# A graph network's attention pass: every fourth row gather adds into zeroed memory instead of writing

### What does this kernel compute?

```python
# first of four layers; the others are graph sums and mixtures of experts
src, trg = concat(edge_index, self loops)
h_prime = (x @ W + b).reshape(n, 8, 32)              # n = 3125 nodes
h_src = jnp.sum(h_prime * a_src, axis=2)
h_trg = jnp.sum(h_prime * a_trg, axis=2)
e = leaky_relu(h_src[src] + h_trg[trg])              # 50000 edges + loops
exp_e = jnp.exp(e - jnp.max(e))
alpha = exp_e / (segment_sum(exp_e, trg)[trg] + 1e-10)
msg = h_prime[src] * alpha[:, :, None]
out = segment_sum(msg, trg)
```

### What does the change do?

The last gather of every lot (chunk numbers 3, 7, 11, ...) is made with an add instead of a plain write. Ahead of it GpSimd sets the slot's 128 x 264 float32 to zero and waits for its own semaphore. The other three gathers of a lot stay as they are, and so does the row-sum pass that uses the same helper.

```diff
-    def gathers(pool, table, rows, ring, free, beside=None):
+    def gathers(pool, table, rows, ring, free, beside=None, adding=lambda n: False):
+        cleared = 0
         for n in range(NCH):
             j = n % ring
             if n >= ring and n % ER == 0:
                 pool.wait_ge(free.sem, free.at(n - ring + ER))
+            if adding(n):
+                cleared += 1
+                nc.gpsimd.memset(rows[:, j, :], 0.0).then_inc(g.pool_step.sem, 1)
+                pool.wait_ge(g.pool_step.sem, g.pool_step.at(cleared))
             nc.gpsimd.indirect_dma_start(out=rows[:, j, :], out_offset=None, in_=table,
-                                         in_offset=bass.IndirectOffsetOnAxis(ap=src_i[:, n:n + 1], axis=0)).then_inc(gath[j].sem, 16)
+                                         in_offset=bass.IndirectOffsetOnAxis(ap=src_i[:, n:n + 1], axis=0),
+                                         compute_op=ALU.add if adding(n) else ALU.bypass).then_inc(gath[j].sem, 16)
...
+    def last_of_lot(n):
+        return n % ER == ER - 1
+
-    def gathers_passed(ring):
+    def gathers_passed(ring, cleared=0):
+        g.pool_step.passed(cleared)
...
-                    gathers(pool, t_att, rows, R, g.msg_done)
+                    gathers(pool, t_att, rows, R, g.msg_done, adding=last_of_lot)
...
-        gathers_passed(AL * ER)
+        gathers_passed(AL * ER, NCH // ER)
```

### Where does the old version spend its time?

One profiled execution on the slowest core, in us unless ns is written; L12 is line 12 of the kernel. 1 busy time (PEld: TensorE's weight loads), 2 busy tenths in 40 slices (PEclk: granted clock), 3 DMA queues, 4 the chain that ended last, 5 costly groups with the idle time before them and its releaser, 6 DMA issues. The chain is left out here.

```text
span 3867.7 us, 60067 instructions
## 1 busy us (share of the span) xinstructions
PE 3141.7 (81%) x17249; PEld 2565.9 (66%) x17249; DVE 2106.6 (54%) x5995; ACT 1561.4 (40%) x4195; POOL 2336.8 (60%) x2298
## 2 busy tenths in 40 slices
PE   4787777469788887668369999978899999996896
PEld 3676766336455454557369999954588788776795
DVE  5888888734555554522401111264577777777423
ACT  4666676223332332322212222121466666665331
POOL 2766775667777777667644343325478888770352
PEclk8666777579899999889679999988999999996898
DMA  7977775010488887256457787655799999992666
GB/s 225 299 197 189 208 212 149 1 28 17 160 283 284 275 284 259 60 173 209 137 182 246 232 254 231 195 151 168 225 263 271 262 272 263 264 261 63 205 212 206
DMA packets 491972, 780.96 MB, mean 202 GB/s; under 512 B 154329, under 2 KB 296994, under 8 KB 491394
## 3 DMA queue, kind: packets, MB, share of 16 engines
q1 hardware_dynamic: 359986, 501.76, 40.8%
q0 software_dynamic: 122608, 266.94, 27.7%
q10 hardware_dynamic: 9056, 8.43, 0.7%
HBM read 603.29 MB, written 173.59 MB: 201 GB/s over the span
## 5 line engine op out<-in xcount | busy, mean ns | idle before, releaser
L1772 POOL DMA_INDIRECT eg_early<-t_edge,src_i x312 | 488.0, 1564 | 151.3 <-issue 87.1
L881 POOL DMA_INDIRECT featT<-t_att,src_i x416 | 410.7, 987 | 179.9 <-issue 101.6
L289 POOL DMA_INDIRECT t_cells<-times_seen,cell x416 | 409.5, 984 | 173.3 <-issue 125.3
L881 POOL DMA_INDIRECT sum_rows<-t_row,src_i x416 | 395.4, 950 | 130.0 <-issue 117.6
L1088 PE MATMUL ps<-ag_hot,ag_msg 128*128 128x128 f32 x1664 | 388.4, 392 | 99.2 <-issue 88.3
L1820 PE MATMUL ps<-eg_w,eg_rT 128*128 128x256 f32 x1664 | 435.0, 384 | 0.0
L1088 PEld LDWEIGHTS ps<-ag_hot,ag_msg 128*128 128x128 f32 x1664 | 336.5, 282 | 131.3 <-issue 118.7
L1499 PE MATMUL ps<-cv_cells,cv_high 128*128 128x384 f32 (+2 forms) x1200 | 323.0, 350 | 84.0 <-DMA cv_cells<-t_cells 84.0
L1221 PEld LDWEIGHTS ps<-sum_hot,sum_rows 128*128 128x128 f32 x1664 | 217.5, 199 | 232.2 <-DMA sum_rows<-t_row,src_i 137.6
L1221 PE MATMUL ps<-sum_hot,sum_rows 128*128 128x128 f32 x1664 | 268.9, 302 | 82.3 <-DMA sum_rows<-t_row,src_i 81.4
L1820 PEld LDWEIGHTS ps<-eg_w,eg_rT 128*128 128x128 f32 x1664 | 285.5, 192 | 60.8 <-issue 39.4
(11 more groups left out here) (454 smaller groups left out, 6573.2 us busy)
## 6 DMA issues: line engine op xcount, KB each, us to landing
cv_cells<-t_cells SPq DMA_DIRECT2D x225, 384.0 KB, 3.7
t_pre<-sum_kept SPq DMA_DIRECT2D x156, 512.0 KB
eg_early<-t_pre SPq DMA_DIRECT2D x156, 512.0 KB, 7.5
t_cells<-zeros SPq DMA_DIRECT2D x21, 1664.0 KB, 8.0
cv_cells<-t_cells SPq DMA_DIRECT2D x75, 448.0 KB, 4.2
xn<-in_L_ffn_W SPq DMA_DIRECT2D x57, 512.0 KB, 3.9
xn<-in_L_ffn_expert_w SPq DMA_DIRECT2D x110, 256.0 KB, 3.5
ag_trow<-t_dst SPq DMA_DIRECT2D x87, 256.0 KB, 9.5
```

Of the source, the lines that this page charges most:

```text
L289: nc.gpsimd.indirect_dma_start(out=t_cells, out_offset=bass.IndirectOffsetOnAxis(ap=cell[:, c:c + 1], axis=0), in_=times_seen[:, c:c + 1], ...
L881: nc.gpsimd.indirect_dma_start(out=rows[:, j, :], out_offset=None, in_=table, in_offset=bass.IndirectOffsetOnAxis(ap=src_i[:, n:n + 1], ax ...
L1772: nc.gpsimd.indirect_dma_start(out=early[:, q % ES, n % 2, :], out_offset=None, in_=t_edge, in_offset=bass.IndirectOffsetOnAxis(ap=src_i[: ...
```

### How long did it take before?

| what | value |
|---|---|
| profiled execution, time | 3869.45 us |
| its span | 3867.7 us |
| first and last start of the attention pass's gathers | 72.5 and 654.1 us |
| gathers of the pass, GpSimd busy | 410.7 us in 416 gathers |
| idle before them | 179.9 us, 70.4 of them ended by VectorE's messages |
| from 272 to 372 us: busy VectorE, GpSimd, TensorE, ScalarE | 87.68, 65.25, 80.34, 66.31 us of 100 |
| from 472 to 572 us: the same | 82.45, 71.34, 78.63, 71.39 us of 100 |

### What did the forecast say?

GpSimd was to bound the attention pass: 104 lots of 6.2 us from 72.5 end at 717, moving the closing reduction from 687 to about 735, 48 us; less 3 for shorter rows, 3877 + 45 = 3922 us, range 3888 to 3950.

### Faster or slower?

The edit cost 1.2% of the run time.

The changed kernel takes 3921.4 us (median of 7 runs, 3912.12 to 3927.05) against 3876.0 us of the kernel before in the same comparison: 1.0115 times as long, 95% interval 1.0102 to 1.0129, that is 45 us more. Its profiled execution took 3918.78 us (span 3917.1).

A forecast was written before the change was run, and what follows sets the result against it.

The forecast's parts named there:

- The pace of the pass: Attention pass: VectorE sets the pace before at 5.36 us a lot; GpSimd, at 5.18, sets it after at 6.2.
- VectorE's lot: Mid-pass before the change: first gathers of neighbouring lots start 5.36 us apart, each having waited for VectorE's messages.
- the sort's steps: VectorE's sort work during the attention pass, claimed to vanish behind GpSimd's longer lot of 6.2 us.
- The price of adding: Last gather of each lot: adding costs about 0.57 us, from edge-stage gathers of 1564 ns against 993.
- The reserve of 3 us for shorter rows: Taken off the 48 us total because edge-stage rows are longer and adding to short ones may cost less.
- Zeroing and its wait: Added to each GpSimd lot: zeroing 128x264 about 0.32 us, semaphore wait and issue around it 0.15 us.
- The lot of 6.2 us: GpSimd's lot after the change: 5.18 + 0.57 + 0.32 + 0.15 us; 104 lots take 645 us.
- the base of 5.18: GpSimd's lot before the change: three gathers at 0.94 and one at 1.16 us, 0.30 us of issue between each.
- the last 12.6 us on VectorE: End of the attention pass: VectorE's time from the last scores to the closing reduction, 12.6 us.
- The work behind the pass: Everything after the closing reduction waits for it and shifts as a whole, by the pass's 48 us.
- The way to the other side: Attention pass: if adding costs nothing extra, GpSimd's lot is 5.65 us, kernel 3877 us; chance within 0.2%: 0.07.
- the ring's lead: GpSimd's lead of some lots in the attention pass, claimed to absorb a 5.65 us lot entirely.

### Why was the prediction right, and where its sum was off?

**The pace of the pass.** The prediction said that VectorE sets the pace before the change, at 5.36 us for a lot of four chunks, with GpSimd close behind at 5.18, and that the change hands the pace to GpSimd. The hand-over was right, and it is the main cause of the 45 us, with 32.7 of them: GpSimd's instructions for a lot became longer than VectorE's mean lot, and the gathered rows came late. In mid-pass the lot went to 5.96 us; over the whole pass, from the first gather's start at 73.3 us to the last one's at 702.55 and 103.75 lots between them, it was 6.07 us (5.61 before, 72.5 to 654.1). VectorE's closing reduction, which ends the pass, came at 719.74 us instead of 687.09, 32.7 us later. GpSimd's waits for VectorE fell from 70.0 to 4.3 us and VectorE's waits for gathered rows rose from 8.9 to 40.4. One trace of each kernel stands behind the 32.7: in three changed kernels whose time stayed within its interval of no change the reduction came at 688.1 to 689.0 us, so 1 to 2 us of it may be scatter.

**VectorE's lot.** The 5.36 us hold only for lots in which VectorE has no sort step to do. The rows of the instruction that opens its messages in each of the 104 lots, before and after the change, give the mean over the pass:

```profile
L1000 DVE TENSOR_TENSOR ag_narrow<-ag_msg,ag_narrow x104: 176/192/196, 86.8 to 679.5; 128x32 fp32r<-128x32 f32 x104
```

```profile
L1010 DVE TENSOR_TENSOR ag_narrow<-ag_msg,ag_narrow x104: 178/193/243, 90.4 to 712.2; 128x32 fp32r<-128x32 f32 x104
```

That is (679.5 - 86.8) / 103 = 5.75 us a lot before and (712.2 - 90.4) / 103 = 6.04 us after. In the sort's part of the pass a lot of VectorE's took 6.00 us already before the change:

```profile
202.10 0.19 DVE L1000 TENSOR_TENSOR ag_narrow<-ag_msg,ag_narrow 128x32 fp32r<-128x32 f32 x1
...
208.10 0.18 DVE L1000 TENSOR_TENSOR ag_narrow<-ag_msg,ag_narrow 128x32 fp32r<-128x32 f32 x1
```

The prediction let the sort's steps vanish behind a longer lot of GpSimd's. In fact the two lots are nearly equal there, and little was lost. The sort's first and last steps, before and after:

```profile
L251 DVE TENSOR_TENSOR stage<-stage x81: 279/287/429, 110.6 to 374.5; 128x128 f32<-128x128 f32 x72, 128x256 f32<-128x256 f32 x9
```

```profile
L251 DVE TENSOR_TENSOR stage<-stage x81: 283/285/421, 115.5 to 384.6; 128x128 f32<-128x128 f32 x72, 128x256 f32<-128x256 f32 x9
```

So 4.9 us were lost ahead of the sort, 5.2 beside it, and the other 22.6 behind it, where VectorE's lots were shorter than GpSimd's. Priced by means, (6.07 - 5.75) x 104 is 33 us.

That it is GpSimd's time, and not what the adding transfers do in memory, was shown by a kernel with no adding gather in the pass, whose slot was zeroed in 18 pieces of 0.90 us together: lots of 6.02 us over the pass, closing reduction at 712.35 us, 3903.59 us in all against 3874.83 before. Neither half of the change explains the loss alone. With the zeroing kept and a plain write, the kernel took 3878.72 us against 3875.67, within its interval of no change. With the adding kept and zeroing in the first round of the ring only, it took 3893.47 us against 3875.67. With the whole change in every second lot only, it took 3886.17 us against 3875.67, and the pass ended 3.0 us late. GpSimd's own mean lot could grow up to VectorE's 5.75 us, by using up the lead that it had gained over the pass, and by these runs no further: at 5.76 us a lot the closing reduction was still at 688.95, at 5.86 it was at 698.85, at 6.07 at 719.74. So the two parts don't add up from zero: the zeroing alone hides under VectorE, the adding alone hides in part, and together they stand out.

**The price of adding.** Forecast as 0.57 us from the adding gathers of a later stage, 1564 ns against 993. Measured: 1.57 against 0.95 us, 0.62 more, although the rows here are half as long; the plain gather behind an adding one takes another 0.03. The reserve of 3 us for shorter rows had no ground. The Trainium skill, "DMA: Bandwidth & Descriptors", section "SWDGE vs HWDGE vs iDMA", says that an accumulating transfer can be issued only from GpSimd and that GpSimd's cores compute the descriptors in software. The trace agrees that the extra time is spent there, 0.62 us of GpSimd's instruction for each.

**Zeroing and its wait.** The zeroing was put at 0.32 us and took 0.34. The wait and the issue around it were put at 0.15 us more, and this term was mis-sized: zeroing starts with no gap behind the gather, the wait behind it is 0.27 us, and it takes the place of the 0.30 us of issue that stood there. So wait and issue cost nothing more than the issue did before.

**The lot of 6.2 us.** This step failed in size. Beside the 0.15 us, the base of 5.18 held a fourth gather of 1.16 us, stretched by 0.21 while VectorE formed its messages; the adding gathers in that place take 1.56 to 1.67 us in mid-pass and are stretched by 0.1 at most, so the 0.21 should not have been carried along. 5.18 - 0.21 + 0.62 + 0.34 + 0.03 - 0.03 = 5.93, and 5.96 was measured. The 0.13 us between 6.2 and the 6.07 of the whole pass are 14 us in 104 lots. Rows were also read 3.0 us behind the end of the last gather (704.13 to 707.15), not 5, and the first gather started 0.8 us later; the last 12.6 us on VectorE were exact. 735 - 14 - 2 + 0.8 = 719.8, and 719.7 was measured. So the pass lost 32.7 us and not 48.

**The work behind the pass.** The prediction let it shift as a whole, and here it missed in the other direction. In the profiled pair, 49.4 us apart, the pass accounts for 32.7 and the work behind it for 16.7. Of those 16.7 us, 9.3 had been lost by the start of the edge stage (first adding gather there at 2800.4 against 2758.4 us) and 7.4 after it. The second part is not told apart from scatter: the edge stage's adding gathers span 6.0 us more than before, and they span 3.4 and 4.9 us more in two kernels whose pass ended as before within 2 us. The first part came back in all three kernels with 52 or 104 adding gathers in the pass (9.3, 9.4 and 10.8 us) against 0.6 to 4.0 us in the four profiles of changed kernels with at most one. In the same three the row-sum gathers last 953 ns in the median and the cell counts' scatters 967, against 946 and 958 before. The two kernels that zeroed the slot in one piece or in 8 and never added stand between, with 949 and 962 ns, so the lengths differ a little even without an adding gather. About 830 such instructions at 7 to 9 ns are 6 to 7 us, which would be most of it, but that is only worked out. Why they are longer is open: a kernel with a single adding gather showed 946 and 958 ns and took 3880.04 us against 3874.83, interval 0.9993 to 1.0021. Whether the number of adding gathers or something else of the program decides wasn't tried.

**The sum.** 3922 us were forecast and 3921.4 measured. That the two agree so closely is luck: a pass put 15 us too long was offset by about 13 us behind it that weren't foreseen (45.4 between the medians, less 32.7). The main step, the hand-over of the pace from VectorE to GpSimd, held.

**The way to the other side.** As the strongest case for no loss the prediction named that adding costs GpSimd nothing extra, with a lot of 5.65 us that the ring's lead absorbs and 3877 us. That a lot of this length is absorbed was sound, since lots of 5.65 us (plain writes behind the zeroing) and 5.76 us (the zeroing cut in 8 pieces) ended the pass at 689.0 us in both kernels; the condition, free adding, didn't come true.

### What carries over to other kernels?

Where two engines take almost the same time for a step, price a change on the second one by its lot time against the first one's mean over the whole pass (here 5.75 us, not the 5.36 of one stretch), not by the sum of what it adds: here 0.34 us a lot vanished, and 0.34 + 0.62 cost 33 us of the pass. Write that lot out row by row, gaps included, and look what each gap was for before adding a new one. An experiment that imitates a load with another must show in its trace that it reached the load, or its null result says nothing.

### What did the runs show of the hardware?

- An indirect gather of 128 rows that adds takes 1.57 us of GpSimd's time against 0.95 for one that writes, for rows of 264 float32; for rows of 512 it is 1.54 against 0.99 in the median. The difference doesn't grow with the row.
- Each adding gather moves 96 more packets on GpSimd's queue. The rows of that queue on the page, of before and of after, give (132592 - 122608) / 104 = 96, with the same bytes; the kernel with a single adding gather had 122704, again 96 more.

```profile
q0 software_dynamic: 122608, 266.94, 27.7%
```

```profile
q0 software_dynamic: 132592, 266.94, 28.6%
```

- Small zeroings behind each other overlap: one of 264 columns took 0.34 us, 8 of 33 took 0.57 together and 18 of 14 or 15 took 0.90, though each is listed with 129 to 145 ns.
- Before the change the fourth gather of a lot took 1.16 us instead of 0.94 when it ran beside VectorE's products of two on-chip tensors (406.97 to 408.40 us beside 407.05 to 408.21), and gathers beside VectorE's sums, which read one operand from PSUM, stayed at 0.94. Where adding gathers ran without the zeroing, one that started together with the four products (201.15 to 202.57 us) took 2.87 us instead of 1.57. A gather beside the short instructions of 32 columns that form the scores (406.01 to 406.75 us) stayed at 0.94. The Trainium skill, "GPSIMD Engine Reference", section "1. Specifications", lists the memory interfaces of GpSimd as shared with VectorE, with contention when a VectorE instruction has two inputs in SBUF. The rows beside the products agree, with 0.2 us for one gather before the change; those beside the scores show nothing of it.
